# Attention division: PV scaled by the estimated inverse straight from its bank on VectorE, without ScalarE's copy

**Profile.** One profiled execution on the slowest core, in us unless ns is written; L12 is line 12 of the kernel. 1 busy time (PEld: TensorE's weight loads), 2 busy tenths in 40 slices (PEclk: granted clock), 3 DMA queues, 4 the chain that ended last, 5 costly groups with the idle time before them and its releaser, 6 DMA issues.

```text
span 1462.7 us, 19068 instructions
## 1 busy us (share of the span) xinstructions
PE 1434.2 (98%) x7021; PEld 1042.5 (71%) x7021; DVE 708.5 (48%) x1205; ACT 708.4 (48%) x1274; POOL 563.3 (39%) x227
## 2 busy tenths in 40 slices
PE   7899999999999999999999999999999999999998
PEld 5655666666656565655588888888888888888887
DVE  6868777777767787676533321212112121131212
ACT  6376758575666758565634422333233332322321
POOL 1067587677858687675310210111201112012110
PEclk9999999999999999999999999999999999999999
DMA  8232322323232322322352210201102020020100
GB/s 297 71 83 56 98 67 81 107 84 113 77 108 55 97 88 83 114 85 59 123 150 75 79 66 1 93 0 46 47 0 93 0 70 23 0 93 0 65 1 29
DMA packets 68435, 105.15 MB, mean 72 GB/s; under 512 B 10552, under 2 KB 19784, under 8 KB 68368
## 3 DMA queue, kind: packets, MB, share of 16 engines
q1 hardware_dynamic: 68368, 104.27, 23.5%
HBM read 55.44 MB, written 16.81 MB: 49 GB/s over the span
## 4 chain that ended last, share of the span: by engine, by line
PE 91%; DVE 5%; ACT 1%; DMA 1%; SPq 1%; issue 1%; DVEq 0%; ACTq 0%
PE up L1609 24%; PE acc L1621 24%; PE proj_bank L1078 14%; PE key_bank L1146 8%; PE pv_bank L1155 8%; PE row_bank L1133 7%; DVE neg_max L894 3%; PE sum_bank L1169 2%; SPq L486 1%; PE turn L1595 1%; DMA gate_now<-gate_scratch 1%; PE proj_bank L1088 1%; PE key_bank L1189 1%; PE sum_bank L1202 0%; PE turn L1375 0%
## 5 line engine op out<-in xcount | busy, mean ns | idle before, releaser
L894 DVE TENSOR_REDUCE neg_max<-row_bank 128x1 f32<-128x512 f32 x512 | 337.3, 683 | 141.5 <-PE row_bank L1133 137.2
L737 ACT ACTIVATE probs<-key_bank 128x512 f32<-128x512 f32 x512 | 299.8, 597 | 164.2 <-PE key_bank L1146 158.2
L1609 PE MATMUL up<-h,w_t 128*128 128x512 f32 x1536 | 369.9, 390 | 0.0
L1621 PE MATMUL acc<-w_t,hidden 128*128 128x512 f32 x1536 | 369.5, 390 | 0.0
L1621 PEld LDWEIGHTS acc<-w_t,hidden 128*128 128x128 f32 x1536 | 287.8, 188 | 59.4
L1609 PEld LDWEIGHTS up<-h,w_t 128*128 128x128 f32 x1536 | 286.8, 188 | 58.6
L1540 DVE TENSOR_TENSOR hidden<-up,hidden 128x512 fp32r<-128x512 f32 x128 | 88.5, 692 | 482.7 <-ACT hidden L1491 482.7
L1482 ACT ACTIVATE up<-up,bias_cols 128x512 f32<-128x512 f32 x128 | 84.8, 662 | 421.9 <-PE up L1609 421.9
L607 POOL TENSOR_TENSOR probs_sum<-probs_sum,probs 128x2048 f32<-128x2048 f32 x59 | 271.9, 4608 | 14.4 <-ACT probs L737 7.9
L1146 PE MATMUL key_bank<-q_stack,k_stack 98*128 98x512 f32 x512 | 218.9, 431 | 2.7 <-ACT probs L737 2.5
L1133 PE MATMUL row_bank<-k_stack,q_stack 96*128 96x512 f32 x512 | 204.5, 410 | 4.8 <-DVE neg_max L894 4.3
(11 more groups left out here) (152 smaller groups left out, 1122.7 us busy)
## 6 DMA issues: line engine op xcount, KB each, us to landing
q_stack<-spare SPq DMA_DIRECT2D x384, 64.0 KB, 2.0
xa<-in_x_dram SPq DMA_DIRECT2D x8, 1024.0 KB, 9.6
resid<-in_x_dram SPq DMA_DIRECT2D x8, 1024.0 KB, 7.1
x_scratch<-resid SPq DMA_DIRECT2D x8, 1024.0 KB, 4.5
xa<-x_scratch SPq DMA_DIRECT2D x8, 1024.0 KB, 5.6
spare<-in_L_cond_w_dram SPq DMA_DIRECT2D x32, 256.0 KB, 3.0
resid<-x_scratch SPq DMA_DIRECT2D x8, 1024.0 KB, 6.3
out_dram<-y SPq DMA_DIRECT2D x7, 1024.0 KB, 4.2
```

The lines of the kernel that those rows point to most:

```text
L737: nc.scalar.activation(probs[kt][:, r, :], key_bank[r % 2][:, :], ACT.Exp).then_inc(exp_done, 1)
L894: nc.vector.tensor_reduce(out=neg_max[:, g % 2, i:i + 1], in_=row_bank[(g + i) % 2][:, :], op=ALU.max, axis=AX.X, negate=True).then_inc(ro ...
L1609: last = nc.tensor.matmul(up[j % 2][:, :], w1_t[i][:, kt, j * P:j * P + P], h[k][:, kt, :], start=(kt == 0 and n == 0), stop=(kt == KD - 1 ...
L1621: last = nc.tensor.matmul(acc[tt][:, :], hidden[j % 2][i][:, tt * P:tt * P + P], w2_t[k][:, j, :], start=(j == 0 and n == 0), stop=(j == N ...
```

**Timings so far.**

| what | value |
|---|---|
| time, median of 3 runs | 1464.97 us (1463.54 to 1465.96) |
| the profiled execution: its own time | 1464.45 us |
| the profiled execution: span | 1462.7 us |
| granted TensorE clock, mean | 0.996 of full speed |
| TensorE (PE) busy | 1434.2 us, 98% |
| VectorE (DVE) busy | 708.5 us, 48% |
| ScalarE (ACT) busy | 708.4 us, 48% |
| GpSimd (POOL) busy | 563.3 us, 39% |
| ScalarE copy of PV (L743) | 32 times, 97.5 to 721.6 us |

**Computes.**

```python
q = (h @ wq.T).reshape(b, n, HKV, REP, HD)
k = (h @ wk.T).reshape(b, n, HKV, HD)
v = (h @ wv.T).reshape(b, n, HKV, HD)
scores = jnp.einsum('bqgrh,bkgh->bgrqk', q, k) * (1.0 / np.sqrt(HD))
a = jax.nn.softmax(scores, axis=-1)
out = jnp.einsum('bgrqk,bkgh->bqgrh', a, v).reshape(b, n, d)
return out @ wo.T
...
h = _ln(x) * (1.0 + sc1) + sh1
x = x + g1 * _gqa_attn(h, wq, wk, wv, wo)
h = _ln(x) * (1.0 + sc2) + sh2
x = x + g2 * _mlp(h, w1, b1, w2, b2)
```

**Patch.** ScalarE no longer copies PV. VectorE multiplies PV in its bank by minus the estimate of the inverse and writes that to SBUF (attn_raw), in beat 10 ahead of the Newton step's product. The second half of the Newton step and the division become one operation, (sum * inverse - 2) * attn_raw, in beat 11. The estimate of the inverse is made in beat 8, right behind the logarithm, no longer in beat 9. PV's bank is released (pv_copied) by VectorE's multiplication instead of ScalarE's copy.

```diff
 PV_AT = {(1, 1): (-2, -1), (2, 3): (0, 1)}
-PV_COPY = (1, 1)
+SCALE_AT = (2, 2)
 SUM_AT = (1, 1)
 LN_AT = (2, 0)
-INVERT_AT = (2, 1)
+INVERT_AT = (2, 0)
 REFINE_AT = (2, 2)
-RECIP_AT = (2, 2)
 DIVIDE_AT = (2, 3)
...
-            def copy_pv(b, g, is_first=False):
-                act.wait_ge(pv_done, tile_no(b, g, TT - 1) + 1)
-                if not is_first:
-                    act.wait_ge(attn_scaled, group_no(b, g))
-                nc.scalar.activation(attn_raw[:, :], pv_bank[:, :], ACT.Copy).then_inc(pv_copied, 1)
...
-                if prev and (kt, r) == PV_COPY:
-                    copy_pv(*prev, is_first=first_group)
...
+            def scale_pv(b, g):
+
+                dve.wait_ge(inverse_ready, group_no(b, g) + 1)
+                dve.wait_ge(pv_done, tile_no(b, g, TT - 1) + 1)
+                nc.vector.scalar_tensor_tensor(out=attn_raw[:, :], in0=pv_bank[:, :], scalar=-1.0, in1=inverse[:, :],
+                                               op0=ALU.mult, op1=ALU.mult).then_inc(pv_copied, 1)
+
             def refine(b, g):
 
                 dve.wait_ge(inverse_ready, group_no(b, g) + 1)
-                nc.vector.tensor_tensor(sum_bank[:, :], sum_bank[:, :], inverse[:, :], ALU.mult).then_inc(sums_taken, 1)
-
-            def reciprocal(b, g):
-
-                dve.wait_ge(sums_taken, group_no(b, g) + 1)
-                nc.vector.scalar_tensor_tensor(out=sum_bank[:, :], in0=sum_bank[:, :], scalar=2.0, in1=inverse[:, :],
-                                               op0=ALU.subtract, op1=ALU.mult).then_inc(refined_done, 1)
+                nc.vector.tensor_tensor(sum_bank[:, :], sum_bank[:, :], inverse[:, :], ALU.mult).then_inc(refined_done, 1)
 
             def divide(b, g):
 
                 n = group_no(b, g) + 1
                 dve.wait_ge(refined_done, n)
                 dve.wait_ge(pv_copied, n)
-                nc.vector.scalar_tensor_tensor(out=sum_bank[:, :], in0=attn_raw[:, :], scalar=-1.0, in1=sum_bank[:, :],
-                                               op0=ALU.mult, op1=ALU.mult).then_inc(attn_scaled, 1)
+                nc.vector.scalar_tensor_tensor(out=sum_bank[:, :], in0=sum_bank[:, :], scalar=2.0, in1=attn_raw[:, :],
+                                               op0=ALU.subtract, op1=ALU.mult).then_inc(attn_scaled, 1)
...
+                if prev and (kt, r) == SCALE_AT:
+                    scale_pv(*prev)
                 if prev and (kt, r) == REFINE_AT:
                     refine(*prev)
-                if prev and (kt, r) == RECIP_AT:
-                    reciprocal(*prev)
```

More of the change, by code:

```diff
@@ L359, in attention @@
         added, sums_ready, log_done, inverse_ready = sem("added"), sem("sums_ready"), sem("log_done"), sem("inverse_ready")
-        sums_taken, refined_done, attn_scaled = sem("sums_taken"), sem("refined_done"), sem("attn_scaled")
+        refined_done, attn_scaled = sem("refined_done"), sem("attn_scaled")
         attn_hi, attn_split = sem("attn_hi"), sem("attn_split")
@@ L855, in after @@
             def after(b):
-                copy_pv(b, HKV - 1)
                 log_sums(b, HKV - 1)
@@ L1049, in after @@
             def after(b):
+                scale_pv(b, HKV - 1)
                 refine(b, HKV - 1)
-                reciprocal(b, HKV - 1)
                 divide(b, HKV - 1)
```

**Estimate beforehand.** TensorE was taken to bound the attention stage. PV bank stalls of 1.5 to 3 us, less the copy's gain of 0.5 to 1 us, came to about +1 us: 1466.0 us, range 1463.5 to 1470.0.

**Outcome.** New time over old: 1.0057, so slower.

The changed kernel takes 1473.36 us as the median of 6 runs (1471.78 to 1477.06), against 1464.26 us for the kernel before, timed beside it. The ratio is 1.0057, 95% interval 1.0046 to 1.0069: slower by 0.57%, 8 to 9 us. The forecast was 1466.0 us with a range to 1470.0.

A forecast was written before the change was run, and what follows sets the result against it.

The forecast's parts named there:

- TensorE bounds the attention stage: Attention stage: TensorE is busy 79.77 of 80 us, so ScalarE's copy costs time only where TensorE waits for ScalarE.
- The end of the stage has nothing to give: After the last group, two ScalarE and three VectorE operations stay in a row, so nothing is gained there.
- The copy gives back 0.5 to 1 us: Attention stage: of TensorE's 2.5 us of waits for exponentials, dropping ScalarE's PV copy gives back 0.5 to 1 us.
- The inverse follows the logarithm at once, and the scaling is then just in time: Group at 390 us: scaling done at 392.05, PV started 391.95; group at 371 us: 0.2 us ahead, just in time.
- Stalls on the PV bank of 0.1 to 0.2 us in half the groups: PV matmuls: late bank release stalls perhaps half of 31 groups by 0.1 to 0.2 us, 1.5 to 3 us together.
- strongest rival: VectorE lags another 0.2 us in most groups: 25 stalls of 0.3 us, 1470.5 us; chance 0.3 for slower.

**Why the prediction was wrong: the inverse put ahead of an exponential that TensorE waits for.**

The main cause of the slowdown is the place of the inverse (the estimate exp(-ln(sum)) on ScalarE). With the inverse alone moved from beat 9 to beat 8, and everything else of the old kernel kept, the kernel took 1473.1 us, 0.45% over the old one (0.31 to 0.60%); the whole change gave 0.57%. TensorE's waits for exponentials were 6.1 us in 14 places in both, against 2.5 in 6 in the old kernel. From the start of the first PV to that of the last, the changed kernel's trace loses 9.7 us, or 7.0 without the 1.0 and 1.7 us that it lost in two stretches at half the granted TensorE clock; the old kernel with the inverse moved has no such stretch there and loses 6.9. With the whole change in place but logarithm and inverse cut to one column (the rest of the columns left out), the ratio to the old kernel was 1.0008 (0.9996 to 1.0019); that shows that the loss hangs on these two operations, but not by which wait. The mechanism: logarithm and inverse in a row move the start of beat 9's exponential from 0.95 to 1.65 us after that of beat 8, and the scores of beat 11 need the bank that it reads.

Point by point:

- **TensorE bounds the attention stage.** Right: it is busy 79.8 of 80 us in a middle stretch, so every wait is added to the time.
- **The end of the stage has nothing to give.** The prediction said that it keeps two operations of ScalarE and three of VectorE in a row. In the two traces the last group's logarithm starts at 723.35 and 731.59, and the split's first operation at 726.84 and 734.96: 3.49 and 3.37 us. The old kernel's copy stood ahead of that logarithm as well, but ended 1.1 us before it started. The step held, but for 0.1 us.
- **The copy gives back 0.5 to 1 us.** Wrong as far as the traces show. With the copy cut to one column the ratio was 1.0001 (0.9988 to 1.0014), TensorE's waits for exponentials were still 2.5 us in 6 places, and the middle six of the eight sequences were 0.1 us shorter. All of the old kernel's 2.5 us lie in the first and the last sequence: from 150 to 690 us it has no such wait.
- **The inverse follows the logarithm at once, and the scaling is then just in time.** The times were right: the scaling took 0.69 us, and in the group that the prediction worked out (near 392 us) it ended 0.47 us ahead of PV. But this step failed by what it left out: it took the inverse from behind beat 9's exponential to ahead of it and asked only what that does for the scaling, not what it does to the exponential. The row of that exponential (start 390.56, 0.61 us long, between logarithm and inverse) was in the trace of the old kernel, and so was the start of the scores that need it, 391.30. Moved by 0.70 us it ends at about 391.87, 0.57 us after that start; the trace of the changed kernel loses 0.59 there. That recurs in the last group of each sequence, and in the first group of a sequence it is 0.3. Less 0.15 and 0.12 us won back in two groups, that is 3.7 of the 4.7 us that the middle six sequences lost. The sum had no term for this wait; TensorE's waits for exponentials went from 2.5 us in 6 places to 6.1 in 14.
- **Stalls on the PV bank of 0.1 to 0.2 us in half the groups.** Nearly absent: two, of 0.5 and 0.2 us, in the first and the last sequence. The reason is no comfort: TensorE came later, since it had waited for the exponential first. In the group near 392 us the scaling ended 1.99 us after the logarithm's start, where the old kernel had started PV 1.86 us after it; so the stall of 0.1 us that the prediction worked out was hidden behind a longer one. With the inverse put back to beat 9 in the changed kernel, PV waited 7.1 us in 16 places for the bank, and the kernel took 1475.1 us, 0.55% over the old one. The danger that the prediction named as its strongest rival, a bank released late by VectorE, was thus real in that variant, and the change as made trades it for another wait of much the same price. The rival's sum was off too: 25 stalls of 0.3 us on 1465.0 us give 1472.5, or 1471.5 to 1472.0 less the gain, and not 1470.5. That this comes close to the measured 1473.4 is chance, as the changed kernel's waits were others.
- **The first and the last sequence were not priced.** The last group's PV came 0.9 us later against the group before it. 0.66 of that is the main cause again: the scores ahead of it had a gap of 1.14 us for the exponential, 0.48 in the old kernel, and 1.14 in the old kernel with the inverse moved. The rest is the scaling, 0.17 us of waiting. VectorE adds the exponentials itself there, 2.3 us in one operation, with the scaling behind it, so this limit lies close: with logarithm and inverse at one column PV waited 1.04 us for the scaling. Behind this the changed kernel's 16 PV matmuls took 3.59 us instead of 1.92, at a granted clock of half speed.

```profile
721.03 0.50 PE L1137 MATMUL key_bank<-q_stack,k_stack 98*128 98x512 f32 x1 [1.14 <-ACT probs L736]
721.70 3.59 PE L1146 MATMUL pv_bank<-probs,v 128*32 128x512 f32 x16 [0.17 <-DVE attn_raw L896]
```

Where the 8.3 us between the two traces' spans lie, by the starts of PV: up to the first PV the changed kernel is 1.4 us ahead; it loses 2.4 us in the first of the eight sequences, 4.7 in the next six, 0.9 at the last group's first PV and 1.7 in the matmuls behind it. The sum of these is 8.3. Of the first sequence's 2.4 us, 1.0 were lost in a stretch at half clock near 112 us. The old kernel's trace has such a stretch near 74 us, ahead of its first PV, and the changed kernel's has none there, which goes with the lead of 1.4 us:

```profile
112.00:114.00 2.00, 2.00 (x8) 0.96 (x11) 1.67 (x3) 1.32 (x3) 1.25 (x1) 0.50 0.41 102
```

```profile
72.00:74.00 2.00, 2.00 (x6) 1.55 (x5) 0.91 (x2) 1.26 (x3) 0.00 (x0) 0.53 0.27 69
```

(The first is the changed kernel, the second the old one; the columns are those of the next rows.) The half clock is not the main cause: at the same mean granted clock of 0.996 the old kernel took 1463.96 to 1466.66 us in nine runs and the changed kernel 1472.76 and 1472.93 in two.

The clock, in the stretch of those last matmuls (window and length in us, busy time of the engines PE, PEld, DVE, ACT, POOL, granted clock, DMA), for the kernel before, the changed kernel, and the old kernel with the inverse alone moved, in this order, each in a fence of its own:

```profile
722.00:724.00 2.00, 2.00 (x15) 0.80 (x8) 0.00 (x0) 0.85 (x3) 0.00 (x0) 1.00 1.01 388
```

```profile
720.00:722.00 2.00, 0.80 (x5) 0.37 (x9) 2.00 (x3) 2.00 (x4) 0.00 (x0) 0.95 1.01 389
722.00:724.00 2.00, 2.00 (x12) 0.54 (x8) 1.97 (x4) 1.11 (x3) 0.00 (x0) 0.50 0.07 25
```

```profile
722.00:724.00 2.00, 1.83 (x14) 0.43 (x6) 1.97 (x4) 1.17 (x3) 0.00 (x0) 1.00 0.03 10
```

0.50 is the level of 1.2 GHz, 1.00 that of 2.4. In the changed kernel TensorE was busy for 0.80 us of the 2 in which the fall began. All four kernels that scale PV straight from its bank (the changed one, and it with the inverse back in beat 9, with the logarithm a beat earlier, or with both at one column) fell to the lower level near the last group and lost 1.4 to 1.7 us there; the last three lost 1.7 more behind it. But the old kernel with the copy at one column had such a stretch near 720 us too, with PV starting on time, so the traces don't tie the fall to the change. The Trainium skill, page "TensorE: Matmul & The Clock Gate", treats TensorE's clock as gated between 1.2 and 2.4 GHz; the levels 0.50 and 1.00 of these rows agree with that.

The Trainium skill, "Perfetto Trace Analysis", section Optimization Strategy, describes the search that finds such a loss: on the engine to be optimized, find the gaps, and which semaphore and which instruction end them. In this case that leads from the gap ahead of the scores (0.32 us at 393.87 in the changed kernel, ended by an exponential) to the exponential and from there to the inverse ahead of it. The prediction did it for one gap, that of PV, and not for the other.

What stays open: whether the stretches at half clock come more often with the change (the mean granted clock was 0.994 to 0.997 in 27 runs of the old kernel, 0.993 to 0.996 in 6 of the changed one, and 0.993 to 0.994 in 4 each of it with the inverse back in beat 9 and with the logarithm earlier); the 1.0 us of single places in the middle sequences; and the reason for the 0.15 and 0.12 us won back in two groups. The 0.15 appears in every kernel whose inverse or VectorE's order differs from the old one's, the 0.12 only with VectorE's new order; no run took either apart.

**What to carry to other kernels.**

When an operation is moved forward on an in-order engine to feed one consumer, look up what stood in the place it takes, and who waits for that: moved by the operation's length, does it still end ahead of its consumer's start? Where a bounding engine has two supplies through the same other engine (here the scores' bank and PV's bank, both through ScalarE), a resource that was released early by a cheap copy is slack worth keeping, and a copy on an engine that is busy half of the time may cost nothing that shows, as here.

**What the runs showed of the hardware that was not expected.**

Two operations of VectorE in which the second uses the first's output start 0.72 us apart, while two that don't depend start 0.60 apart. In the old kernel (product, reciprocal):

```profile
371.31 0.68 DVE L905 TENSOR_TENSOR sum_bank<-sum_bank,inverse 128x512 f32<-128x512 f32 x1
372.03 0.70 DVE L910 SCALAR_TENSOR_TENSOR sum_bank<-sum_bank,inverse 128x512 f32<-128x512 f32 x1
```

In the changed kernel (scaling, product):

```profile
373.40 0.67 DVE L896 SCALAR_TENSOR_TENSOR attn_raw<-pv_bank,inverse 128x512 f32<-128x512 f32 x1
374.00 0.69 DVE L902 TENSOR_TENSOR sum_bank<-sum_bank,inverse 128x512 f32<-128x512 f32 x1
```

The old kernel's 32 pairs of the first kind start 0.71 to 0.73 us apart, the changed kernel's 32 of the second 0.59 to 0.61. On ScalarE, in the changed kernel's group near 392 us, the inverse starts 0.63 us after the logarithm that it reads (392.07 to 392.70), where the logarithm starts 0.48 us after the exponential ahead of it, which it does not read (391.59 to 392.07). So a dependent pair on one engine costs 0.12 to 0.15 us more than its place in the order suggests. The Trainium skill, "VectorE: DVE Perf Modes", section The DRAIN you can't avoid, tells of eight copies that took as long with a semaphore after each as with one after the last; for pairs that depend on each other, as here, the rows show the extra 0.12 us.
